# Attention output weights multiplied on the chip with the router's and the network's first weights

**Profile.** One profiled execution on the slowest core, in us unless ns is written; L12 is line 12 of the kernel. 1 busy time (PEld: TensorE's weight loads), 2 busy tenths in 40 slices (PEclk: granted clock), 3 DMA queues, 4 the chain that ended last, 5 costly groups with the idle time before them and its releaser, 6 DMA issues.

```text
span 2097.4 us, 30259 instructions
## 1 busy us (share of the span) xinstructions
PE 1910.0 (91%) x9408; PEld 1307.1 (62%) x9408; DVE 1463.9 (70%) x2600; ACT 1264.6 (60%) x3962; POOL 1273.5 (61%) x1274
## 2 busy tenths in 40 slices
PE   4789999999999999885487999999999999999998
PEld 4667777777777776662244655647556575665755
DVE  6699999999999999991256554646546465454522
ACT  2667888888888888663255554645546364454522
POOL 2378999999999999887656443444344354440000
PEclk8799999999999999998588999999999999999999
DMA  4422333333333333304465333334333333331011
GB/s 134 177 100 108 130 126 133 130 118 119 124 124 132 128 133 121 121 31 135 128 206 173 88 95 105 94 100 110 91 107 96 106 100 93 106 86 55 28 50 48
DMA packets 134449, 230.09 MB, mean 110 GB/s; under 512 B 33619, under 2 KB 89046, under 8 KB 128914
## 3 DMA queue, kind: packets, MB, share of 16 engines
q1 hardware_dynamic: 99938, 161.97, 22.1%
q0 software_dynamic: 33024, 65.27, 11.5%
q10 hardware_dynamic: 1328, 0.91, 0.1%
HBM read 211.47 MB, written 44.70 MB: 122 GB/s over the span
## 4 chain that ended last, share of the span: by engine, by line
PE 41%; issue 5%; ACT 4%; another core or an unknown queue 2%; DVE 1%; DMA 0%; DVEq 0%; ACTq 0%; SPq 0%
PE attn_psum L1739 10%; PE attn_psum L1725 9%; PE attn_psum L1683 5%; PE attn_psum L1669 4%; PE attn_psum L1649 4%; PE attn_psum L1656 4%; PE attn_psum L1640 2%; PE attn_psum L1757 2%; PE attn_psum L1630 1%; ACT prob L1348 1%; ACT xh L1385 1%; ACT th L1386 1%; ACT p_t L1354 0%; ACT k_t L1338 0%
## 5 line engine op out<-in xcount | busy, mean ns | idle before, releaser
L883 DVE TENSOR_TENSOR_SCAN hid<-scan_psum,dbu 128x1024 f32<-128x1024 f32 x256 | 582.6, 2276 | 6.1 <-ACT scan_psum L540 6.1
L1021 PE MATMUL scan_psum<-hid,ident 128*128 128x256 f32 x2048 | 520.5, 385 | 42.0 <-POOL hid L487 41.8
L1021 PEld LDWEIGHTS scan_psum<-hid,ident 128*128 128x128 f32 x2048 | 379.5, 191 | 206.6 <-issue 105.8
L1492 DVE CUSTOM_DVE_ANT_0 prob<-attn_psum,mask 128x336 f32<-128x336 f32 x256 | 120.1, 505 | 392.2 <-PE attn_psum L1649 204.4
L1354 ACT COPY p_t<-attn_psum 112x384 f32<-112x384 f32 x256 | 122.2, 482 | 360.0 <-PE attn_psum L1656 251.5
L487 POOL TENSOR_TENSOR hid<-hid,kv_at 128x1024 f32<-128x1024 f32 x128 | 306.3, 2406 | 32.7 <-DVE hid L883 32.3
L487 POOL TENSOR_TENSOR hid<-hid,bc 128x1024 f32<-128x1024 f32 x128 | 306.0, 2404 | 25.1 <-DVE hid L883 24.8
L1739 PE MATMUL attn_psum<-w,ffn_hid 128*128 128x512 f32 x512 | 238.9, 596 | 5.0 <-DVE y_sb L1556 5.0
L1725 PE MATMUL attn_psum<-xs_in,w 128*128 128x256 f32 x1024 | 232.7, 381 | 6.7 <-ACT xs_in L1360 5.7
L1282 POOL DMA_INDIRECT kv_at<-kv_scratch,new_now x192 | 202.0, 1052 | 58.8 <-issue 58.8
L1268 POOL COPY old_now<-idx_old 112x3 int32<-112x3 int32 x61 | 21.1, 346 | 344.7 <-PE attn_psum L1669 343.5
(11 more groups left out here) (197 smaller groups left out, 3155.3 us busy)
## 6 DMA issues: line engine op xcount, KB each, us to landing
kv_at<-bc_scratch SPq DMA_DIRECT2D x16, 2048.0 KB, 7.2
bc<-bc_scratch SPq DMA_DIRECT2D x16, 2048.0 KB, 7.3
q_scratch<-qg SPq DMA_DIRECT2D x32, 260.0 KB, 2.0
early<-q_scratch SPq DMA_DIRECT2D x32, 260.0 KB
x_pair<-in_x_pairs SPq DMA_DIRECT2D x32, 256.0 KB, 2.8
kv_scratch<-kvg SPq DMA_DIRECT2D x32, 256.0 KB, 2.0
w<-in_w SPq DMA_DIRECT2D x8, 1024.0 KB
a_scratch<-a_sb SPq DMA_DIRECT2D x32, 256.0 KB
```

The costliest lines, as they stand in the source:

```text
L883: nc.vector.tensor_tensor_scan(hid[:, k % RING, :, :].rearrange("p n t -> p (n t)"), decay[k % 2], dbu[:, k % RING, :, :].rearrange("p n t ...
L1021: mm = nc.tensor.matmul(yc, ident[:], hid[:, k % RING, i, :], start=False, stop=(k % 4 == 3 and i == 3))
```

**Starting point.**

- median of 3 executions: 2101.74 us (2092.77 to 2103.02)
- profiled execution: 2099.15 us, span of the core 2097.4 us
- TensorE (PE) busy: 1910.0 us, 91%
- VectorE (DVE) busy: 1463.9 us, 70%
- ScalarE (ACT) busy: 1264.6 us, 60%
- GpSimd (POOL) busy: 1273.5 us, 61%
- TensorE weight loads (PEld): 1307.1 us, 62%, beside the matmuls

**Computes.**

```python
o = o.transpose(0, 2, 1, 3).reshape(Bx, Tx, H * HD)
attn = jnp.einsum('bto,do->btd', o, Wo)           # the input x of the part below
...
scores = jnp.einsum('bld,d->bl', x, w_r) + b_r
_, idx = jax.lax.top_k(scores, k)                 # k = half of the tokens
x_sel = jnp.take_along_axis(x, idx[:, :, None], axis=1)
h = jax.nn.gelu(jnp.einsum('bkd,df->bkf', x_sel, w1) + b1)
out_sel = jnp.einsum('bkf,fd->bkd', h, w2) + b2
out = jnp.zeros_like(x).at[batch_ix, idx].set(out_sel)
```

**Change tried.**

`project` is replaced by four transposes of the heads (`turn_o`), so the bank and all behind it hold heads of tokens instead of projected rows. `Wo` is folded once: fold 0 gives `w_or` (`Wo` times the router's weights, on every partition), folds 1 to 16 give the blocks of `Wo` times `w1`, which take the place of `w1`. A fold is four accumulating 128 x 512 matmuls into one bank, and ScalarE copies it out. Folds are placed one in a window, from pair 1, window 0 to pair 5, window 0. The parts of `w1` go to a buffer inside `ffn_hid`, the first before the pairs.

```diff
+    NFOLD = 1 + NCH * NCH
+        fold_bank = psum[:, 7, :]
-        w_r = sb("w_r", [P, D])
+        w_r = sb("w_r", [P, NCH])
+        w_or = sb("w_or", [P, D])
+        w1_in = [ffn_hid[:, NF // 2 * i:NF // 2 * i + NF // 2, :].rearrange("p f t -> p (f t)")
+                 .rearrange("p (c n) -> p c n", c=NCH) for i in range(2)]
-        res = [sb(f"res{i}", [P, NCH, P]) for i in range(2)]
+        res = [w_o[:, i, :].rearrange("p (c t) -> p c t", c=NCH) for i in range(2)]
...
+        def fold_no(m, w):
+            n = 4 * (m - 1) + w
+            return n if 0 <= n < NFOLD else None
...
             def load_x1(t, tt):
                 n = 2 * t + tt
+                if n == 0:
+                    sp.wait_ge(pe_fold, NFOLD)
...
+            def load_w1(n):
+                if n > 1:
+                    sp.wait_ge(pe_fold, 1 + NCH * (n - 1))
+                sp.dma_start(w1_in[n % 2], A["w1"][:, :, D * n:D * n + D]).then_inc(ld_w1[n % 2], 16)
...
                     sp.wait_ge(pe_sc, 8 * m + 2)
-                    sp.dma_start(W["w1"][:, c, :], A["w1"][:, c, :]).then_inc(s_w, 16)
+                    if m < NCH:
+                        load_w1(m)
...
-            sp.dma_start(w_r[:], A["w_r"].partition_broadcast(P)).then_inc(s_late, 16)
+            sp.dma_start(w_r[:], A["w_r"]).then_inc(s_late, 16)
...
+            load_w1(0)
             pairs(sp, pair)
...
+            def take_fold(n):
+                act.wait_ge(pe_fold, n + 1)
+                b, c = (n - 1) // NCH, (n - 1) % NCH
+                nc.scalar.copy(w1[:, c, D * b:D * b + D] if n else w_or[:], fold_bank).then_inc(act_fold, 1)
...
                     if w == 2 and parts.prev:
                         take_a(m - 1, 2 * i + j // 2, 1 - h)
+                    if fold_no(m, w) is not None:
+                        take_fold(fold_no(m, w))
...
-                v.tensor_tensor_reduce(r_junk[:], a_sb[:], w_r[:], 1.0, 0.0, ALU.mult, ALU.add, r_s[:]
+                v.tensor_tensor_reduce(r_junk[:], a_sb[:], w_or[:], 1.0, 0.0, ALU.mult, ALU.add, r_s[:]
...
-            def project(m):
-
-                if isinstance(m, int) and m == 0:
-                    pe.wait_ge(s_late, 16 * NLATE)
+            def turn_o(m):
+
                 pe.wait_ge(act_o, m + 1)
                 wait(pe, dve_keep, 2 * m)
                 for c in range(4):
-                    mm = nc.tensor.matmul(a_bank, o_t[:, c, :], w_o[:, c, :], start=(c == 0), stop=(c == 3))
+                    mm = nc.tensor.transpose(a_bank[:, P * c:P * c + P], o_t[:, c, :], ident[:])
                 mm.then_inc(pe_a, 1)
+
+            def fold(n):
+
+                if n == 0:
+                    pe.wait_ge(s_late, 16 * NLATE)
+                else:
+                    b, c = (n - 1) // NCH, (n - 1) % NCH
+                    pe.wait_ge(ld_w1[b % 2], 16 * (b // 2 + 1))
+                    pe.wait_ge(act_fold, n)
+                for k in range(NCH):
+                    left = w_o[:, k, P * c:P * c + P] if n else w_r[:, k:k + 1].to_broadcast([P, P])
+                    right = w1_in[b % 2][:, k, :] if n else w_o[:, k, :]
+                    mm = nc.tensor.matmul(fold_bank, left, right, start=(k == 0), stop=(k == NCH - 1))
+                mm.then_inc(pe_fold, 1)
...
                     if w == 2 and parts.prev:
-                        project(m - 1)
+                        turn_o(m - 1)
+                    if fold_no(m, w) is not None:
+                        fold(fold_no(m, w))
                     if w == 1 and parts.nxt:
                         turn_k(m + 1, i + (j + 1) // 4, (j + 1) % 4, 0, 0)
```

More of the change, by code:

```diff
@@ L1105, in attention_ffn_block @@
         ffn_hid = sb("ffn_hid", [P, NF, FT])
+        w1_in = [ffn_hid[:, NF // 2 * i:NF // 2 * i + NF // 2, :].rearrange("p f t -> p (f t)")
+                 .rearrange("p (c n) -> p c n", c=NCH) for i in range(2)]
         y_sb = sb("y_sb", [P, D])
         keep_in = [sb(f"keep_in{i}", [P, P]) for i in range(2)]
-        res = [sb(f"res{i}", [P, NCH, P]) for i in range(2)]
+        res = [w_o[:, i, :].rearrange("p (c t) -> p c t", c=NCH) for i in range(2)]
         s_c, s_late = W["a_const"], sem("a_late")
-        s_w = sem("s_w_ffn")
+        s_w, ld_w1 = sem("s_w_ffn"), [sem(f"ld_w1{i}") for i in range(2)]
+        pe_fold, act_fold = sem("pe_fold"), sem("act_fold")
         scale_ok, now_ok, pool_mark = sem("scale_ok"), W["now_ok"], sem("pool_mark2")
@@ L1214, in load_x1 @@
                 n = 2 * t + tt
+                if n == 0:
+                    sp.wait_ge(pe_fold, NFOLD)
                 for k in range(2):
                     wait(sp, st_res[k], 16 * n, sp_mark)
-                    sp.dma_start(res[k][:], S["x1p"][:, :, bass.ds((2 * n + k) * GRP, GRP)]).then_inc(ld_x1[k], 16)
+                    sp.dma_start(res[k], S["x1p"][:, :, bass.ds((2 * n + k) * GRP, GRP)]).then_inc(ld_x1[k], 16)
             def store_out(t, tt):
@@ L1223, in store_out @@
                     sp.dma_start(out.rearrange("c p t -> p c t")[:, :, bass.ds((2 * n + k) * GRP, GRP)],
-                                 res[k][:]).then_inc(st_res[k], 16)
+                                 res[k]).then_inc(st_res[k], 16)
+            def load_w1(n):
+                if n > 1:
+                    sp.wait_ge(pe_fold, 1 + NCH * (n - 1))
+                sp.dma_start(w1_in[n % 2], A["w1"][:, :, D * n:D * n + D]).then_inc(ld_w1[n % 2], 16)
             def pair(m, i, j, parts):
@@ L1503, in router_score @@
                     dve.wait_ge(s_late, 16 * NLATE)
+                    dve.wait_ge(act_fold, 1)
                 dve.wait_ge(act_a, m + 1)
                 wait(dve, pe_row, m)
-                v.tensor_tensor_reduce(r_junk[:], a_sb[:], w_r[:], 1.0, 0.0, ALU.mult, ALU.add, r_s[:]
+                v.tensor_tensor_reduce(r_junk[:], a_sb[:], w_or[:], 1.0, 0.0, ALU.mult, ALU.add, r_s[:]
                                        ).then_inc(dve_rc, 1)
@@ L1561, in residual @@
                 dve.wait_ge(ld_x1[k], 16 * (n + 1))
-                flat = res[k][:].rearrange("p c t -> p (c t)")
+                flat = res[k].rearrange("p c t -> p (c t)")
                 v.tensor_tensor(flat, s_bank(t, tt), flat, ALU.add).then_inc(dve_r, 1)
@@ L1714, in ffn_first @@
                     wait(pe, dve_r, 4 * t - 2)
-                    if isinstance(t, int) and t == 0:
-                        pe.wait_ge(s_w, 32 * NCH)
+                    if t == 0:
+                        pe.wait_ge(act_fold, NFOLD)
                 if last_tile(t):
@@ L1731, in ffn_second @@
                 if w == 0 and part == 0:
+                    if t == tt == 0:
+                        pe.wait_ge(s_w, 16 * NCH)
                     if tt == 0:
@@ L1872, in layouts @@
     a["q_scale2"] = f(np.stack([qs, np.concatenate([qs[HALF:], qs[:HALF]])]))
-    wo = inp["L0_cond2_Wo"].T.reshape(2, 2, 2, HD, D).transpose(0, 2, 1, 3, 4).reshape(NCH, P, D)
-    a["w_o"] = f(wo.transpose(1, 0, 2))
+    wo = inp["L0_cond2_Wo"].reshape(D, 2, 2, 2, HD).transpose(0, 1, 3, 2, 4)
+    a["w_o"] = f(wo.reshape(NCH, P, D).transpose(1, 0, 2))
     kb = inp["L0_cond2_k_blocks"].transpose(0, 2, 1, 3).reshape(NROW, G * HD)
@@ L1882, in layouts @@
     a["lens_row"] = f(inp["itok_B_37_3939"])
-    a["w_r"] = f(inp["L0_ffn_w_r"])
+    a["w_r"] = f(inp["L0_ffn_w_r"].reshape(NCH, P).T)
     a["b_r"] = f(inp["L0_ffn_b_r"].reshape(1))
```

**After the run.** The kernel now needs 2.7% less time.

| | before | after |
|---|---|---|
| median of 8 executions | 2099.32 us (2092.77 to 2103.02) | 2042.12 us (2035.36 to 2047.36) |
| profiled execution, span | 2099.15 us, 2097.4 us | 2044.85 us, 2043.2 us |
| TensorE busy | 1910.0 us, 91% | 1862.5 us, 91% |
| VectorE, ScalarE, GpSimd busy | 1463.9, 1264.6, 1273.5 us | 1463.9, 1271.6, 1278.3 us |

The ratio is 0.9728 (95% interval 0.9708 to 0.9748): 57.2 us less. The forecast was 2050 us, 2030 to 2076.

The account below looks back on a forecast made before the run. The prediction took TensorE to set the pace where the change acts, full in the network stage and about 81% busy earlier. Gain 88 - 33 - 4 = 51 us gave 2050 us, 2030 to 2076 in 8 of 10 cases.

Parts of the forecast that it names:

- TensorE sets the pace where the network runs: From 1300 to 1500 us TensorE is busy 194 of 200 us at full granted clock; other engines stand near half.
- 88 us come back in the network stage: Projections 4 to 31, pairs without a full set of folds, should return nearly all of 28 times 3.15 us.
- 28 pairs at 3.15 us: Projections 4 to 31: each 3.84 us projection becomes four transposes, priced like the query transposes, removing 3.15 us per pair.
- a slower outcome: About 2139 us: folds at 5.5 us, nothing hidden, half of 88 us back as softmax waits; slower by over 0.5%: 0.03.
- The pairs with folds grow by 8 us each, 37 us with the last fold: Pairs 1 to 4 each net 12.2 us more work, some 4 us hidden: 33 us; the last fold, pair 5, up to 4.
- some 4 us per pair: Part of each fold pair's net 12.2 us that should fall into TensorE idle time, 19% of 22.4 us.
- four times 3.15, 12.6 us: Projection time taken off in pairs 1 to 4, 3.15 us each, against 15.4 us of folds added in each.
- about 65 us: Total gain if the denser work in the early pairs lifts their granted clock, 0.83, to full.
- 51 us forecast: Whole-kernel gain: 88 us returned, less 33 us for four fold pairs and 4 us for the last fold.

**Why the prediction was right, and which of its terms were not.**

The main cause, as measured: 27 projections went out of the stretch that TensorE fills, from the first network matmul to the end. With transposes in place of those 27 alone and nothing else changed, the kernel took 2051.29 us against 2126.35 us before on the same chip, 75.1 us less. With transposes in place of all 32 it took 2048.35 us against 2126.66 us on another chip, 78.3 us less, and the stretch after the first network matmul was 73.6 us shorter than in the kernel that had folds and projections both. The folds take back about 20 us of it: 18.4 us (2070.67 against 2052.23 us) in the changed kernel, 22.0 us (2148.7 against 2126.66 us) beside the projections. Those two effects make up the measured 57 us; with the projections put back and the folds kept, the kernel is 0.9% slower than before, so nothing else in the change pays for the folds.

- **"TensorE sets the pace where the network runs": right.** It is busy for 194 of 200 us there before the change and 192 after, at the full granted clock.
- **"88 us come back in the network stage": mis-sized; 73.8 us came back in the traces of the two kernels.** The prediction took 28 pairs at 3.15 us. After the first network matmul there are 27 projections, which were busy 99.8 us against 17.7 us for their transposes: 82.1 us, 3.04 us each. (The 3.15 us were an average over all 32, and the five early ones were busy 4.64 us each.) TensorE's whole busy time there fell by 79.3 us (894.1 to 814.8 us), as records overlap with their neighbours, and 5.5 us returned as idle time (31.7 to 37.2 us). The waits that grew are those for ScalarE's copies: the transposes of the softmax result and of the keys wait 12.9 and 3.7 us in that stretch of the changed kernel, before it was 7.3 and 2.4 us, while other waits shrank. Projections did cover a little of the softmax chain, about a twelfth of the time that they took (6.9 of 82.1 us), not the half that the prediction had supposed where it priced a slower outcome.

The projections of the stretch from the first network matmul on, in the kernel before, and their transposes in the changed kernel:

```profile
L1683 PE MATMUL attn_psum<-w_o,o_t 128*128 128x512 f32 x216 | 99.8, 605 | 0.0
```

```profile
L1712 PE MATMUL attn_psum<-ident,o_t 128*128 128x128 f32 x108 | 17.7, 286 | 0.0
```

TensorE's waits in the stretch from the first network matmul on (line, waited for: us, times, longest), kernel before and then the changed kernel:

```profile
PE attn_psum L1656 <- ACT p_t L1354: 7.3, 6, 1.4
PE attn_psum L1725 <- ACT xs_in L1360: 5.7, 7, 0.8
...
PE attn_psum L1640 <- ACT k_t L1338: 2.4, 7, 0.3
```

```profile
PE attn_psum L1687 <- ACT p_t L1377: 12.9, 11, 2.0
PE attn_psum L1768 <- ACT xs_in L1383: 5.8, 7, 0.8
...
PE attn_psum L1671 <- ACT k_t L1361: 3.7, 10, 0.6
```

- **"The pairs with folds grow by 8 us each, 37 us with the last fold": mis-sized; the early stretch, from the query transposes of pair 1 to the first network matmul, grew by 21.7 us**, 129.6 to 151.3 us, and a pair from 22.4 to about 26.5 us (three steps between 1067.80 and 1147.15 us). The prediction let idle time swallow some 4 us per pair and left the rest of the pair as slow as it was. The swallowed time was not too small: idle time fell by 12.2 us (24.2 to 12.0), where four pairs at 4 us make 16. Two other terms were. First, the rest of the pair sped up: at the early granted clock of 0.86 the five groups of attention instructions (transposes of keys, queries and softmax results, scores, values) took 86.0 us of that stretch, and with the folds between them, at 0.93, the same instructions took 78.5 us. Second, the five projections that went out of this stretch were busy 23.2 us, 4.64 us each, and their transposes 3.7 us: 19.5 us removed, where the prediction took off four times 3.15, 12.6 us. Each of the two is about half of the 15 us by which the cost was too high. The prediction had named a faster early clock only as the end of its range (a gain of "about 65 us").
- **The two errors cancel.** 14 us too much gain in the network stretch, 15 us too much cost in the early one (3 us of each only because the prediction counted the fifth projection's gain with the later ones): that 51 us forecast came so near the 57.2 us measured is partly luck.
- **Hidden, how much and by what.** With transposes in both, with and without folds, on one chip: the folds are busy 62.5 us; the early stretch grows by 10.9 us (139.82 to 150.67 us), or by 7.6 us if it is counted from the scan's last matmul. Idle time shrinks from 41.6 to 11.6 us, which is 30 us; the five attention groups shrink from 97.7 to 80.6 us, which is 17 us. The remaining 4.5 us are overlap between groups and smaller groups. So the folds are neither free nor paid in full; the total times say the same, 2062.44 to 2078.89 us with folds and 2051.03 to 2059.10 us without. With half the products in each fold, on another chip, the early stretch was 1.1 us longer than with none, which suggests that the first half is nearly free and the second half costs; but these are single profiled executions, and in total time the half folds cost 7.7 us with overlapping ranges, so this is not shown.
- **What stays open.** The times put the price of the folds at 18.4 us, the early stretch shows 10.9 us of it. The network stretch of the changed kernel varied from 852.0 to 884.7 us between two executions profiled on two chips, so single traces can't place the other 7.5 us. What the long execution shows is the clock again. TensorE is busy 831.0 us there, against 817.3 us for the same work with transposes alone on the same chip, 8.0 us of the difference in the second network layer (247.3 against 239.3 us). After a wait for a softmax copy a group of four records of that layer takes 2.92 us, where such groups took 1.88 us just before and a little later; the granted clock is 0.66 in the 5 us that follow that wait. Why that execution had more of these places is open.

Timeline of TensorE in that execution of the changed kernel:

```profile
1255.03 1.88 PE L1784 MATMUL attn_psum<-w,ffn_hid 128*128 128x512 f32 x4
1259.04 0.51 PE L1687 MATMUL attn_psum<-ident,prob 128*112 128x128 f32 x3 [2.13 <-ACT p_t L1377]
...
1261.34 2.92 PE L1784 MATMUL attn_psum<-w,ffn_hid 128*128 128x512 f32 x4
...
1265.81 1.88 PE L1784 MATMUL attn_psum<-w,ffn_hid 128*128 128x512 f32 x4
```

**What to carry to other kernels.**

Price removed work by the stretch that it leaves, and added work by the stretch that it enters: here 3.04 us of TensorE time per pair returned nine tenths of itself in a stretch that TensorE fills, and 65 us of new work cost some 20 us in one where it waited. One-time weight folding belongs where the engine waits on others; here it was spread one fold to a window of the pipeline, and no other placement was tried. Before adding up such a stretch, ask at which granted clock it runs: filling the waits can also make the work that was already there faster.

**What was not expected of the hardware.**

Taking TensorE work away made a stretch longer. With the five early projections in place the stretch before the first network matmul took 132.84 us, with transposes instead 139.82 us, on one chip and with no other difference, one profiled execution each (on another chip transposes alone took 138.32 us); TensorE's idle time rose from 26.3 to 41.6 us and its granted clock fell from 0.85 to 0.77. The total times of the two are equal within their scatter (2051.29 and 2052.23 us). The same attention instructions ran slower where TensorE was less full: over the kernels of this study the five groups of attention instructions took 97.7 us at a granted clock of 0.77, 95.8 at 0.78, 88.0 at 0.85, 86.0 at 0.86, 83.1 at 0.90, and 78.5 to 80.6 at 0.93 to 0.94. Single steps show the two levels. In the kernel with transposes alone (timeline of TensorE, pair 2) the query transposes come after a wait of 4.49 us:

```profile
1086.17 1.09 PE L1630 MATMUL attn_psum<-ident,q_rot 128*128 128x128 f32 x4 [4.49 <-ACT k_t L1338]
1087.19 1.66 PE L1669 MATMUL attn_psum<-p_t,kv_at 112*64 112x128 f32 x12
1088.78 1.12 PE L1683 MATMUL attn_psum<-ident,o_t 128*128 128x128 f32 x4
```

They take 1.09 us, the value products 1.66 and the head transposes 1.12 us; in the changed kernel, where a fold and other matmuls ran up to them without a wait, the same three took 0.66, 0.88 and 0.66 us (its timeline, 1092.63 to 1094.52 us). The granted clock is 0.50 over the first three steps and 1.00 over the second three: the lower and the higher of the clock's two levels, 1.2 and 2.4 GHz.

The Trainium skill, page "TensorE: Matmul & The Clock Gate", section "HAM oscillation — how this bites in real kernels", says that waits between groups of matmuls (there for DMA) let TensorE's clock fall, so that the next group starts slow, and advises to order the work so that the engine stays busy. This case agrees: filling the waits raised the stretch's granted clock from 0.77 to 0.93. Whether the kind of instruction (transposes in place of matmuls) lowers the clock beside the waits that it leaves was not separated here.
